# Inverse norms of q and k on tiles of 256 columns instead of 512

**Profile.** The page is one execution under the profiler, slowest core; times in us unless marked ns, Lnnn a source line. Parts: engine busy times, 40 slices in busy tenths (PEclk is TensorE's granted clock), DMA queues, the critical chain, the costliest instruction groups (busy, mean ns, idle before and its releaser), DMA issues.

```text
span 3640.4 us, 162578 instructions
## 1 busy us (share of the span) xinstructions
PE 3354.2 (92%) x72292; PEld 2039.7 (56%) x72292; DVE 2980.3 (82%) x3125; ACT 2597.5 (71%) x3333; POOL 3118.6 (86%) x2478
## 2 busy tenths in 40 slices
PE   7999999688999999999999999999999999999996
PEld 4666666355555555555555555555555555555553
DVE  7888888578888888888888888888888788888883
ACT  6777777456777777777677787777876778776763
POOL 3655555589999999999999999999999999999992
PEclk9999999799999999999999999999999999999997
DMA  1000000144554545444455455554545454545442
GB/s 64 5 5 5 8 5 28 47 107 106 129 116 108 126 98 137 109 115 118 108 120 126 111 125 116 119 120 104 128 101 124 111 120 115 126 112 117 109 109 60
DMA packets 163879, 347.54 MB, mean 95 GB/s; under 512 B 32876, under 2 KB 42352, under 8 KB 156912
## 3 DMA queue, kind: packets, MB, share of 16 engines
q1 hardware_dynamic: 163184, 337.15, 39.4%
HBM read 24.54 MB, written 4.19 MB: 8 GB/s over the span
## 4 chain that ended last, share of the span: by engine, by line
PE 35%; POOL 22%; DVE 9%; issue 6%; ACT 3%; SPq 3%; DMA 2%; DVEq 0%; ACTq 0%; POOLq 0%
PE psA L692 19%; PE psB L692 15%; DVE h L1319 4%; POOL sq L1426 4%; POOL h L1422 3%; POOL h L1421 3%; POOL pb L1446 3%; SPq L484 3%; POOL n_a L1433 2%; POOL n_a L1429 2%; DVE sum L1330 1%; DVE ts L1311 1%; DMA kf<-h 1%; POOL n_a L1436 1%; POOL f_cl L1456 1%
## 5 line engine op out<-in xcount | busy, mean ns | idle before, releaser
L1393 POOL TENSOR_TENSOR pt<-wk,pt 128x256 f16<-128x256 f32 (+3 forms) x256 | 368.0, 1453 | 284.9 <-ACT pt L926 195.2
L1426 POOL TENSOR_TENSOR sq<-sq 128x512 f32<-128x512 f32 x384 | 486.7, 1277 | 49.1 <-ACT sq L1009 47.1
L1421 POOL TENSOR_TENSOR h<-h,ts 128x512 f32<-128x512 f32 x384 | 500.9, 1304 | 18.3 <-DVE ts L1311 18.1
L1422 POOL TENSOR_TENSOR h<-h,ts 128x512 f32<-128x512 f32 x384 | 496.0, 1292 | 0.0
L1446 POOL TENSOR_TENSOR pb<-pb,rc 128x1024 f32<-128x1024 f32 x192 | 365.3, 1902 | 32.8 <-DVE rc L1332 29.8
L1319 DVE TENSOR_TENSOR h<-h,psA 128x1024 f32<-128x1024 f32 x288 | 332.7, 1210 | 9.6 <-PE psA L692 8.4
L1301 DVE TENSOR_TENSOR h<-psA,t_rot 128x1024 f32<-128x1024 f32 x240 | 290.5, 1210 | 36.8 <-ACT sq L1009 16.8
L1311 DVE TENSOR_TENSOR ts<-psA,t_rot 128x1024 f32<-128x1024 f32 x240 | 291.3, 1214 | 0.2 <-POOL h L1422 0.2
L1009 ACT ACTIVATE sq<-psA 128x1024 f32<-128x1024 f32 x240 | 245.3, 1022 | 58.8 <-PE psA L692 57.7
L1323 DVE TENSOR_REDUCE negm<-psA 128x16 bf16<-128x1024 f32 x96 | 117.0, 1219 | 155.3 <-PE psA L692 155.3
L1330 DVE TENSOR_REDUCE sum<-pb 128x16 f32<-128x1024 f32 x192 | 232.7, 1212 | 4.7 <-ACT pb L1042 3.1
(11 more groups left out here) (372 smaller groups left out, 11140.3 us busy)
## 6 DMA issues: line engine op xcount, KB each, us to landing
qf<-h SPq DMA_DIRECT2D x768, 136.0 KB
kf<-h SPq DMA_DIRECT2D x768, 136.0 KB
vev<-vo SPq DMA_DIRECT2D x192, 256.0 KB
vev<-vo SPq DMA_DIRECT2D x192, 224.0 KB
stage<-wqk SPq DMA_DIRECT2D x24, 256.0 KB, 4.8
stage<-wvl SPq DMA_DIRECT2D x12, 256.0 KB, 4.8
stage<-wof SPq DMA_DIRECT2D x12, 256.0 KB, 4.0
xb<-xt SPq DMA_DIRECT2D x8, 256.0 KB, 7.7
```

The costliest lines, as they stand in the source:

```text
L1393: e.tensor_tensor(pt[g][pr][:, :, 1, o:o + w], wk[(slot_of(s)[0] - 1) % SLOTS][:, :, 0:w], pt[g][pr][:, :, 0, o:o + w], ALU.subtract).then ...
L1421: e.tensor_tensor(halves_of(h, 0), halves_of(h, 0), t[1], ALU.subtract)
L1422: e.tensor_tensor(halves_of(h, 1), halves_of(h, 1), t[0], ALU.add).then_inc(ended["ad"])
L1426: e.tensor_tensor(sqb[c][:, 0, :], sqb[c][:, 0, :], sqb[c][:, 1, :], ALU.add).then_inc(ended["qa"])
```

**Starting point.**

| what | value |
|---|---|
| median of three runs | 3656.12 us |
| the profiled execution's own time | 3642.16 us |
| its span in the profile | 3640.4 us |
| TensorE matmul busy | 3354.2 us (92%) |
| GpSimd busy | 3118.6 us (86%) |
| VectorE busy | 2980.3 us (82%) |
| ScalarE busy | 2597.5 us (71%) |
| mean granted TensorE clock | 0.981 of full speed |

**Task.**

```python
def l2norm(t):
    return t / jnp.maximum(jnp.linalg.norm(t, axis=-1, keepdims=True), 1e-12)

def attn_layer(x, Wqkv, qs, ksc, Wo):
    q, k, v = jnp.split(x @ Wqkv, 3, -1)          # 16 heads of 64, windows of 32 tokens
    q, k, v = (sh(q), sh(k), sh(v))
    q = l2norm(q) * qs
    k = l2norm(k) * ksc
    q = q * cos * scale + rotate_half(q) * sin * scale
    k = k * cos * inv + rotate_half(k) * sin * inv
    out = local_attention(q, k, v)
    return out @ Wo

for i in range(6):
    x = attn_layer(shift_tokens(x), ...) + x
    x = ffn_layer(shift_tokens(x), ...) + x
```

**Modification.** The 512 tokens of a chunk are laid out as two halves of 256. Of the 32 rows of a chunk, even rows hold the sums of tokens 0 to 255 and odd rows those of tokens 256 to 511; the 8 distinct rows repeat four times, and the three bf16 parts use 24 of the 32. Two selecting matrices build the sums, the second matmul adding to the first, and two spreading matrices take them apart. All tiles of the norms are 256 columns wide. The constants grow by 32 and 128 columns.

```diff
-    heads = (q // W == np.arange(W)[None, :] % 4) * 1.0
-    spread = ((q % W < 12) & (q % 4 == k // W)) * 1.0
+    j = np.arange(W)[None, :]
+    heads = np.concatenate([((q // W == j % 8 // 2) & (j % 2 == b)) * 1.0 for b in range(2)], 1)
+    spread = np.concatenate([((q % W < 24) & (q % 8 // 2 == k // W) & (q % 2 == b)) * 1.0 for b in range(2)], 1)
...
-    less = np.concatenate([1.0 * (q % W >= 4), 1.0 * (q % W >= 8)], 1)
+    less = np.concatenate([1.0 * (q % W >= 8), 1.0 * (q % W >= 16)], 1)
...
-        n_s = sb("n_s", [128, S])
+        n_s = sb("n_s", [128, S // 2])
...
-        n_r, n_a = (sb("n_" + x, [128, S]) for x in "ra")
-        n_c, n_b = (sb("n_" + x, [128, S], BF16) for x in "cb")
+        n_r, n_a = (sb("n_" + x, [128, S // 2]) for x in "ra")
+        n_c, n_b = (sb("n_" + x, [128, S // 2], BF16) for x in "cb")
...
                 elif kind == "ss":
-                    for c in range(4):
-                        p = mm(o[32 * c:32 * c + 32, 0:512], heads, sqb[c][:, 0, :], tile_position=(0, 32 * c))
+                    for b in range(2):
+                        for c in range(4):
+                            p = mm(o[32 * c:32 * c + 32, 0:256], heads[:, W * b:W * b + W], sqb[c][:, 0, 256 * b:256 * b + 256],
+                                   b == 0, b == 1, tile_position=(0, 32 * c))
...
                 elif kind == "bc":
-                    for x in range(2):
-                        rows = slice(64 * k + 32 * x, 64 * k + 32 * x + 32)
-                        p = mm(o[:, 512 * x:512 * x + 512], spread[rows, :], n_b[rows, :], tile_position=(64 * k + 32 * x, 0))
+                    for b in range(2):
+                        for x in range(2):
+                            rows, at = slice(64 * k + 32 * x, 64 * k + 32 * x + 32), 512 * x + 256 * b
+                            p = mm(o[:, at:at + 256], spread[rows, b, :], n_b[rows, :], tile_position=(64 * k + 32 * x, 0))
...
-                    e.activation(n_s[:, :], psum(("ss", v))[:, 0:512], ACT.Relu, bias=t_eps[:, 2:3]).then_inc(ended["nr"])
+                    e.activation(n_s[:, :], psum(("ss", v))[:, 0:256], ACT.Relu, bias=t_eps[:, 2:3]).then_inc(ended["nr"])
```

More of the change, by code:

```diff
@@ L231, in flat @@
             return t.rearrange("p a b -> p (a b)")
-        t_mats = sb("t_mats", [128, 384 + W + 2])
-        ident, center, mean, heads, less = (t_mats[:, a:z] for a, z in ((0, 128), (128, 256), (256, 384), (384, 416), (416, 418)))
-        t_masks = sb("t_masks", [128, 384 + 2 * W + 128], BF16)
+        t_mats = sb("t_mats", [128, 384 + 2 * W + 2])
+        ident, center, mean, heads, less = (t_mats[:, a:z] for a, z in ((0, 128), (128, 256), (256, 384), (384, 448), (448, 450)))
+        t_masks = sb("t_masks", [128, 384 + 2 * W + 256], BF16)
         identb = t_masks[:, 0:128]
@@ L240, in program @@
         keyid = t_masks[:, 384:384 + 2 * W]
-        spread = t_masks[:, 384 + 2 * W:384 + 2 * W + 128]
+        spread = t_masks[:, 384 + 2 * W:384 + 2 * W + 256].rearrange("p (b n) -> p b n", b=2)
         t_scl = sb("t_scl", [128, L, 4])
@@ L271, in program @@
         wbig = flat(ot[0])[:, 0:3 * 1024]
-        st_masks, st_left, t_wmod, st_wo = (flat(ot[1])[:, a:z] for a, z in ((0, 1344), (1344, 1600), (1600, 2368),
-                                                                             (2368, 3392)))
+        st_masks, st_left, t_wmod, st_wo = (flat(ot[1])[:, a:z] for a, z in ((0, 1472), (1472, 1728), (1728, 2496),
+                                                                             (2496, 3520)))
         o16 = [[flat(t)[:, 2048 * z:2048 * z + 2048].bitcast(F16).rearrange("p (a s) -> p a s", a=8) for z in range(2)]
@@ L1179, in vector @@
                         e.wait_ge(s_const, 48)
-                        e.tensor_copy(t_masks[:, :], st_masks[:, 0:576])
-                        e.tensor_copy(t_half.rearrange("p h m n -> p (h m n)"), st_masks[:, 576:1344])
+                        e.tensor_copy(t_masks[:, :], st_masks[:, 0:704])
+                        e.tensor_copy(t_half.rearrange("p h m n -> p (h m n)"), st_masks[:, 704:1472])
                         for t in ngm:
```

**Estimate beforehand.** GpSimd (28.5 us) and TensorE (28.0 us) nearly fill each 29.7 us half; relieving GpSimd leaves TensorE the limit at 28.3 us. Half of the 1.4 us room over 96 halves gives 3656 - 67 = 3589 us, range 3525 to 3645 us.

**Effect.** The edit hardly moved the run time (-0.48%).

| kernel | median | runs | ratio to before |
|---|---|---|---|
| before | 3661.28 us | 18 | |
| after | 3644.20 us | 18 | 0.9952, 95% interval 0.9940 to 0.9964 |

The change makes the kernel 17 us (0.5%) faster. The forecast was 3589 us, 67 us faster, with a range of 3525 to 3645 us.

What follows compares the result with a forecast made beforehand.

Steps and rivals of the forecast that it cites:

- The saving on GpSimd: Five GpSimd steps of the inverse norms, local layers: 5.5 us a half falls to 3.05 us, 2.45 us less.
- The cost on TensorE: TensorE's sums and spreading of the norms: 16 matmuls a half instead of 8, 0.3 us more a half.
- The way to be slower: Narrow matmuls and weight loads on TensorE don't overlap: about 2 us more a half, near 3690 us; chance of slower 0.09.
- The sum: Local layers: TensorE at 28.3 of 29.7 us a half becomes the limit; at most 1.4 us gained, 134 us in all.
- a flat half for the rest: TensorE still waits for VectorE and ScalarE, so half the possible gain counts: 0.7 us a half, 67 us over 96 halves.
- TensorE as the next limit: With GpSimd relieved in the local layers, TensorE needs 28.3 us a half and becomes the limit.

**Why the prediction was wrong: who ended TensorE's waits was never read.**

The change made the kernel 17 us faster (3661.3 to 3644.2 us, ratio 0.9952, 0.9940 to 0.9964). The forecast of 67 us had the direction right and the size wrong by a factor of four. Below, a half is one of the 96 passes over eight heads of one sample in one layer, and the stretch is the 2200 us from 1300 to 3500 us, which lie in the local layers.

**The saving on GpSimd.** I expected the five steps of the inverse norms to fall from 5.5 to 3.05 us a half. They fell to 3.23 us, and GpSimd's busy time by 209 us in all. Right, if 0.2 us short: the 256-column multiply takes 0.73 us, not 0.69 us. So this step didn't fail.

**The cost on TensorE.** I expected twice as many matmuls for summing and spreading the norms to cost 0.3 us a half, 29 us. With the matmuls doubled and the tiles left wide the kernel was 4 us slower (ratio 1.0011, 0.9993 to 1.0028); with the tiles narrow and the matmuls left as before it was 0.3% faster than with both, 11 us. The term was too large, and that made the forecast gain smaller, not larger. The way to be slower, 2 us a half of exposed weight loads, did not come: TensorE's busy time rose by 9 us in all.

**The sum: this step failed.** It said that TensorE, at 28.3 us a half, becomes the limit, that 29.7 - 28.3 = 1.4 us can be gained, and it took half of that. It treated TensorE's whole idle time, 1.7 us a half, as if GpSimd's work stood behind it, with a flat half for the rest. The waits of the kernel before say otherwise: in the stretch TensorE was idle for 129 us, and GpSimd ended 17.7 + 10.1 + 7.7 = 35.5 us of it. That is 0.48 us a half, 46 us over 96 halves. As an estimate it bounds what TensorE could win directly from a faster GpSimd; waits that GpSimd lengthens through a third engine aren't in it. With the narrow tiles alone the kernel gained 29 us (ratio 0.9922, 0.9899 to 0.9945). So even with the cost of the doubled matmuls taken out, half of the room, 67 us, was not there to be had. After the change GpSimd ends only 5.1 us of TensorE's idle time.

**The main cause of the small gain.** GpSimd was the busiest engine of the stretch, at 96%, but TensorE, at 94% nearly as full, waited for it for only 35.5 us. The 181 us that GpSimd was freed of in the stretch turned into its own waiting: for ScalarE's split of the norms 93 us (12 us before), for ScalarE's squares 77 us (29 us), for VectorE's sums 72 us (10 us). That no more was left to win on GpSimd was tested: with the five steps cut further to 64 columns, it lost another 162 us of work and the kernel did not get faster (ratio 0.9968, 0.9948 to 0.9989). The Trainium skill, Perfetto Trace Analysis, section Identifying the Most-Contended Engine, calls the engine with the highest occupancy the most contended one and says to optimize it first, with other measures for TensorE. Here that was GpSimd in the stretch, and 209 us less of its work gave 17 us, 29 us with the matmuls not doubled; this case bears the rule out poorly, and the measurement decides. The next section of the page, Optimization Strategy, has the reader find the gaps of the engine being optimized and what blocks it there. Asked of TensorE instead of GpSimd, that question gives the 35.5 us of 129 us that told how little there was to win.

**TensorE as the next limit.** The prediction made TensorE the limit once GpSimd was relieved. This was half right. The chain of waits after the change runs over TensorE for 52% of the span (35% before) and over GpSimd for 3% (22% before). But TensorE's work is no hard floor. With one of three products of each q and k projection left out, its busy time fell by 126 us and the changed kernel gained 43 us (0.9952 to 0.9834). The same cut gave the kernel before 19 us (ratio 0.9948, 0.9927 to 0.9970), so the two engines do share the limit: without that product the narrow tiles are worth 42 us instead of 17 us. There GpSimd had ended 43.1 us of TensorE's waits in the stretch before the tiles were narrowed, 56 us over 96 halves, so the sum of waits bounded the gain again. Part of what did not come back went with the granted clock: it was 0.971 and 0.973 in the two kernels without the product, against 0.979 and 0.980 with it. Among runs of the unchanged kernel 0.001 of the clock goes with about 3 us, so this is some 20 us of each, an estimate. Cutting VectorE's multiplication by the norms to half, 190 us of work, gave 16 us; both cuts together, 62 us. No engine's work sets the period alone.

**Reading a busy TensorE.** Matmul records overlap. The left-out product has 768 matmuls with a mean record of 0.385 us, 296 us by that; 24 of the same shape run in 5.29 us, so they would occupy 169 us. The busy time fell by 122 us and 126 us, less than that; the lower granted clock, 0.970 against 0.979 in the pair of traces after the change, lengthens the rest by about 30 us, an estimate. The Trainium skill, Trainium Kernel Development and Optimization, section Performance Expectations, calls matmul busy time a bad metric for how close a kernel is to roofline, because matmuls are pipelined. The trace agrees that they are: records of 0.385 us start 0.22 us apart.

**What stays open.** A cut of 141 us on TensorE and 188 us on VectorE together gave back 62 us. The rest is spread over waits for PSUM to be emptied, for transfers, over a lower granted clock (0.972), and over gaps of TensorE that no other engine ended (93 of 2200 us, more below). How much each is worth isn't separated, and no new order of the steps was tried.

**What to carry to other kernels.**

Before counting on work taken off a nearly full engine, add up the waits of the other engines that this engine ends; here they were 36 of 2200 us, 46 us over the kernel, while the engine at 96% shed 209 us. In this kernel of five engines with fixed orders, anything from none to a third of one engine's freed time came back; leaving work out on a copy tells which. Compare the granted clock of the two kernels when work is left out, as it can fall and hide part of the gain. Give the work removed at the pace of the pipeline (0.22 us a matmul), not at the length of a record (0.385 us).

**What was unexpected of the hardware.**

TensorE has gaps inside groups of matmuls between which the program has no wait. In this timeline of the kernel after (start us, length us, engine and form, count, idle before), it stops for 0.90 us within one run of score matmuls:

```profile
2001.65 1.07 PE L693 MATMUL psA<-kf,qf 64*32 64x64 f32 x85
2003.62 0.33 PE L693 MATMUL psA<-kf,qf 64*32 64x64 f32 x11 [0.90 <-issue]
```

Such idle time, which no other engine ended, adds up in the same 2200 us to 37 us before and 66 us after. It was 54 us with the narrow tiles alone, 59 us with the doubled matmuls alone, 66 us with the five steps on 64 columns and 78 us with VectorE's work cut. With the product left out it was 50 us in the kernel before and 62 us in the kernel after, and 93 us with TensorE's and VectorE's work both cut. Each figure is from one execution.

The DMA view has a companion for these gaps, a queue that carries instructions. The kernel after, in the 2200 us (packets, MB, share), and then from 2001.0 to 2001.4 us, about 2.5 us before the matmuls above went on:

```profile
q8 instruction: 385, 6.31, 1.2%
q8 instruction: 1, 0.02, 16.9%
```

That is one packet of 16 KB for every 252 matmuls and weight loads. In the nine traces together, TensorE has 416 such gaps of 0.5 us or more in the stretch; 405 of them end 2.2 to 3.1 us after a packet of this queue began. Of the 552 gaps of that length that another engine or a transfer ended, 140 do (25%), and of random moments 16%. The 85 matmuls above and their 85 weight loads took 1.07 us, so 252 instructions at that pace last 1.6 us, less than these 2.2 to 3.1 us. So TensorE most likely waits for its own instructions to arrive; this is inferred from the timing, and no run tested it.

A GpSimd operation on float32 pairs took 0.32 us at 64 columns, 0.73 us at 256 and 1.28 us at 512, so 64 columns still cost 44% of the time of 256.
